# Whole-unit maxima and another split of the query/key preparation in a grouped attention on one core

### What is the reference?

```python
def _L0_attn_b_ref(x, ln_scale, ln_bias, Wq, Wkv, qn_scale, qn_bias, kn_scale, kn_bias, Wout):
    DIM_HEAD, HEADS, GROUPS = 64, 16, 4
    ...
    xn = _layernorm(x, ln_scale, ln_bias)
    q = (xn @ Wq).reshape(b, n, HEADS, d).transpose(0, 2, 1, 3)
    k, v = jnp.split(xn @ Wkv, 2, axis=-1)
    ...
    q = _layernorm(q, qn_scale, qn_bias)
    k = _layernorm(k, kn_scale, kn_bias)
    qg = q.reshape(b, g, hg, n, d)
    dots = jnp.einsum('bghqd,bgkd->bghqk', qg, k) * scale
    attn = jax.nn.softmax(dots, axis=-1)
    out = jnp.einsum('bghqk,bgkd->bghqd', attn, v)
    return out.transpose(0, 3, 1, 2, 4).reshape(b, n, g * hg * d) @ Wout
```

### Which lines change?

The maximum of a unit is taken by one reduction over 1024 columns in place of two over 512, and TensorE waits for the whole unit before it where it waited for the same half. The combine of a window's partial maxima is an elementwise maximum of two tensors in place of a reduction over four. The affine step of each query or key block (scale and bias) goes from ScalarE to VectorE, after unit 13 (first block) or 15 (second block). Of the four high copies of a query block ScalarE makes three, now after the exponential of unit 0 of the next window, and VectorE makes the fourth; both subtractions and this copy come after unit 1, where they came after units 1 and 2. For a key block the high copy comes after the exponential of unit 14, where it came after 13, and the subtraction stands before the reduction of unit 15, where it stood after it.

```diff
--- before.py
+++ after.py
@@ -177,7 +177,7 @@
         KA = [sb(f"KA{i}", [128, S], F32R, mem) for i in range(2)]
         KB = [sb(f"KB{i}", [66, S], F32R, mem) for i in range(2)]
         Vb = [sb(f"Vb{i}", [128, NCH, 64], F32, mem) for i in range(2)]
-        b_pmax = sb("b_pmax", [128, 32, 4], F32, mem)
+        b_pmax = sb("b_pmax", [128, 32, 2], F32, mem)
         b_nmax = sb("b_nmax", [128, 32], F32, mem)
         b_hi = sb("b_hi", [8, 128], F32R, mem)
         b_lo = sb("b_lo", [8, 128], F32R, mem)
@@ -1613,18 +1613,14 @@
         def act_head_high(act, head):
             kind, i, b = head
             normed_r, cols = normed[:, columns_of(head)], block_columns(b)
-            col = 4 if kind == "k" else 2
-            act.wait_ge(s["ln_half"], norms_to(head))
-            act.activation(normed_r, normed_r, ACT.Identity, scale=b_cols[:, col:col + 1],
-                           bias=b_cols[:, col + 1:col + 2]).then_inc(s["ln_done"], 1)
             act.wait_ge(s["ln_done"], norms_to(head))
             if kind == "k":
                 act.activation(KA[i % 2][:, cols], normed_r, ACT.Copy).then_inc(s["b_khi"], 1)
             else:
                 for hh in range(2):
-                    for q in (QA, QB):
-                        act.activation(q[i % 2][hh][0:64, cols], normed_r[64 * hh:64 * hh + 64, :], ACT.Copy)\
-                           .then_inc(s["b_qhi"], 1)
+                    act.activation(QA[i % 2][hh][0:64, cols], normed_r[64 * hh:64 * hh + 64, :], ACT.Copy)\
+                       .then_inc(s["b_qhi"], 1)
+                act.activation(QB[i % 2][1][0:64, cols], normed_r[64:128, :], ACT.Copy).then_inc(s["b_qhi"], 1)
 
         def pool_head(pool, head):
             r = nth(head) % 4
@@ -1649,7 +1645,13 @@
             dve.wait_ge(s["ln_centred"], norms_to(head))
             dve.tensor_tensor(normed[:, cols], centred[:, cols], o, ALU.mult).then_inc(s["ln_half"], 1)
 
-        def dve_head_low(dve, head, both=(0, 1)):
+        def dve_head_affine(dve, head):
+            cols, col = columns_of(head), 4 if head[0] == "k" else 2
+            dve.wait_ge(s["ln_half"], norms_to(head))
+            dve.tensor_scalar(normed[:, cols], normed[:, cols], b_cols[:, col:col + 1], b_cols[:, col + 1:col + 2],
+                              ALU.mult, ALU.add).then_inc(s["ln_done"], 1)
+
+        def dve_head_low(dve, head):
             kind, i, b = head
             normed_r, cols = normed[:, columns_of(head)], block_columns(b)
             if kind == "k":
@@ -1657,32 +1659,33 @@
                 dve.tensor_tensor(KB[i % 2][0:64, cols], normed_r[0:64, :], KA[i % 2][0:64, cols].bitcast(F32),
                                   ALU.subtract).then_inc(s["b_klo"], 1)
             else:
-                for hh in both:
-                    dve.wait_ge(s["b_qhi"], START + 4 * (NB * i + b) + 2 * hh + 2)
+                high = START + 3 * (NB * i + b)
+                for hh in range(2):
+                    dve.wait_ge(s["b_qhi"], high + (3 if hh else 1))
                     dve.tensor_tensor(QA[i % 2][hh][64:128, cols], normed_r[64 * hh:64 * hh + 64, :],
                                       QA[i % 2][hh][0:64, cols].bitcast(F32), ALU.subtract).then_inc(s["b_qlo"], 1)
-
-
-        def pe_max_unit(pe, pair, n, o, ring):
+                dve.tensor_copy(QB[i % 2][0][0:64, cols], QA[i % 2][0][0:64, cols].bitcast(F32))\
+                   .then_inc(s["b_qlo"], 1)
+
+
+        def pe_max_unit(pe, pair, n, o):
 
             i, hh, u = n // 4, n // 2 % 2, n % 2
             par, kv = pair % 2, pair // 2 % 2
             if n % 16 == 0:
                 done = NB * pair + n // 16 + 1
-                pe.wait_ge(s["b_qhi"], START + 4 * done)
-                pe.wait_ge(s["b_qlo"], START + 2 * done)
+                pe.wait_ge(s["b_qhi"], START + 3 * done)
+                pe.wait_ge(s["b_qlo"], START + 3 * done)
                 pe.wait_ge(s["b_zero"], START + 2 * done)
             if n == 0:
                 pe.wait_ge(s["b_klo"], START + NB * (pair // 2 + 1))
-            at = B_UNITS * pair + n - ring
-            for x, a in enumerate((0, 512)):
+            for a in (0, 512):
                 cols = slice(1024 * u + a, 1024 * u + a + 512)
-                if at >= 0 and (ring == 1 or pair == 0):
-                    pe.wait_ge(s["b_max"], START + 2 * at + x + 1)
                 pe.matmul(o[:, a:a + 512], QA[par][hh][:, 128 * i:128 * i + 128], KA[kv][:, cols],
                           start=True, stop=False)
-                pe.matmul(o[:, a:a + 512], QB[par][hh][:, 128 * i:128 * i + 128], KB[kv][:, cols],
-                          start=False, stop=True).then_inc(s["b_s1"], 1)
+                mm = pe.matmul(o[:, a:a + 512], QB[par][hh][:, 128 * i:128 * i + 128], KB[kv][:, cols],
+                               start=False, stop=True)
+            mm.then_inc(s["b_s1"], 1)
 
         def pe_beside(pe, p, n):
 
@@ -1778,8 +1781,10 @@
             pe.wait_ge(s["ln_half"], norms_to(HEADS[2 * NB - 1]))
             for n in range(B_UNITS):
                 pe_beside(pe, FIRST, n)
-                pe_max_unit(pe, 0, n, slot[n % 3], 3)
-            pe.wait_ge(s["b_max"], START + 2 * B_UNITS)
+                if n >= 3:
+                    pe.wait_ge(s["b_max"], START + n - 2)
+                pe_max_unit(pe, 0, n, slot[n % 3])
+            pe.wait_ge(s["b_max"], START + B_UNITS)
 
             def scores(p, n):
                 at = B_UNITS * p + n
@@ -1821,7 +1826,8 @@
 
             def maxima(p, n):
                 if p + 1 < PAIRS:
-                    pe_max_unit(pe, p + 1, n, slot[2], 1)
+                    pe.wait_ge(s["b_max"], START + B_UNITS * (p + 1) + n)
+                    pe_max_unit(pe, p + 1, n, slot[2])
 
             for p in range(PAIRS):
                 for n in range(0, B_UNITS, 2):
@@ -1848,6 +1854,8 @@
             k, w = n % 16, n // 16
             first, second = heads_beside(p, w)
             m, v = maxima_before(p, w), values_beside(p, w)
+            if not before and k == 0 and heads_beside(p, w - 1)[1]:
+                act_head_high(act, heads_beside(p, w - 1)[1])
             if not before and k == 7 and first:
                 act_head(act, first, HEAD)
             if before and k == 8 and second:
@@ -1861,10 +1869,8 @@
                 act.wait_ge(s["b_v"], START + 2 * kv + half + 1)
                 act.activation(Vb[kv % 2][:, 8 * half:8 * half + 8, :].rearrange("p k d -> p (k d)"), HEAD, ACT.Copy)\
                    .then_inc(s["b_vsb"], 1)
-            if not before and k == 13 and first:
+            if not before and k == 14 and first:
                 act_head_high(act, first)
-            if not before and k == 15 and second:
-                act_head_high(act, second)
 
         def act_grouped(act):
             act_norm(act, LN_B)
@@ -1941,18 +1947,15 @@
 
 
         def dve_max_unit(dve, pair, n, o):
-            for x in range(2):
-                u = 2 * (n % 2) + x
-                dve.wait_ge(s["b_s1"], START + 2 * (B_UNITS * pair + n) + x + 1)
-                dve.tensor_reduce(b_pmax[:, n // 2, u:u + 1], o[:, 512 * x:512 * x + 512], AX.X, ALU.max)\
-                   .then_inc(s["b_max"], 1)
+            dve.wait_ge(s["b_s1"], START + B_UNITS * pair + n + 1)
+            dve.tensor_reduce(b_pmax[:, n // 2, n % 2:n % 2 + 1], o[:, :], AX.X, ALU.max).then_inc(s["b_max"], 1)
 
         def dve_combine(dve, m):
             rows = slice(8 * (m % NB), 8 * (m % NB) + 8)
-            dve.wait_ge(s["b_max"], START + 32 * (m + 1))
-            dve.tensor_reduce(b_nmax[:, rows].rearrange("p (h i) -> p i h", h=2),
-                              b_pmax[:, rows, :].rearrange("p (i h) u -> p i h u", h=2), AX.X, ALU.max)\
-               .then_inc(s["b_comb"], 1)
+            dve.wait_ge(s["b_max"], START + 16 * (m + 1))
+            dve.tensor_tensor(b_nmax[:, rows].rearrange("p (h i) -> p i h", h=2),
+                              b_pmax[:, rows, 0].rearrange("p (i h) -> p i h", h=2),
+                              b_pmax[:, rows, 1].rearrange("p (i h) -> p i h", h=2), ALU.max).then_inc(s["b_comb"], 1)
 
         def dve_beside(dve, p, n, before):
 
@@ -1975,17 +1978,22 @@
                        .then_inc(s["b_los"], 1)
                 if k == 13 and first:
                     dve_head_scale(dve, first, HEAD)
-                if k == 15 and second:
-                    dve_head_scale(dve, second, HEAD)
+                if k == 15:
+                    if first:
+                        dve_head_low(dve, first)
+                    if second:
+                        dve_head_scale(dve, second, HEAD)
             else:
-                if k in (1, 2) and heads_beside(p, w - 1)[1]:
-                    dve_head_low(dve, heads_beside(p, w - 1)[1], (k - 1,))
-                if k == 15 and first:
-                    dve_head_low(dve, first)
+                if k == 1 and heads_beside(p, w - 1)[1]:
+                    dve_head_low(dve, heads_beside(p, w - 1)[1])
```

(5 more changed lines are left out.)

### What did one profiled run look like?

One profiled execution on the slowest core, in us unless ns is written; L12 is line 12 of the kernel. 1 busy time (PEld: TensorE's weight loads), 2 busy tenths in 40 slices (PEclk: granted clock), 3 DMA queues, 4 the chain that ended last, 5 costly groups with the idle time before them and its releaser, 6 DMA issues. The chain is left out here.

```text
span 6606.0 us, 186540 instructions
## 1 busy us (share of the span) xinstructions
PE 5876.7 (89%) x75443; PEld 3954.0 (60%) x75443; DVE 4586.9 (69%) x5856; ACT 3394.8 (51%) x4009; POOL 4226.5 (64%) x2048
## 2 busy tenths in 40 slices
PE   8998996888888888879999999999688888888887
PEld 4334334766666666656555555555376666666665
DVE  6345345988888888857656556553388888888886
ACT  1431434666666666633444434443366666666664
POOL 0000005888888888833777777778788788888884
PEclk6665667999999999989999999999899999999999
DMA  0000002222222222210000000000122222222221
GB/s 24 1 1 2 1 1 57 62 71 73 66 64 67 70 64 64 63 28 1 1 1 1 1 1 1 1 1 1 35 62 73 63 70 62 73 65 68 64 66 48
DMA packets 187705, 254.28 MB, mean 38 GB/s; under 512 B 60348, under 2 KB 81336, under 8 KB 186680
## 3 DMA queue, kind: packets, MB, share of 16 engines
q1 hardware_dynamic: 186840, 242.02, 14.1%
HBM read 38.98 MB, written 1.57 MB: 6 GB/s over the span
## 5 line engine op out<-in xcount | busy, mean ns | idle before, releaser
L1937 POOL TENSOR_TENSOR XB<-XB,Pb 128x1024 f32<-128x1024 f32 x448 | 1070.1, 2389 | 338.6 <-ACT Pb L1897 297.7
L909 POOL TENSOR_TENSOR sin_qk<-raw_qk,rot 128x512 f32<-128x512 f32 x768 | 1002.7, 1327 | 78.5 <-ACT raw_qk L817 48.4
L1947 DVE TENSOR_REDUCE b_pmax<-slot 128x1 f32<-128x512 f32 x1024 | 653.6, 683 | 325.1 <-PE slot L1684 324.1
L1897 ACT ACTIVATE Pb<-slot 128x1024 f32<-128x1024 f32 x512 | 502.6, 1024 | 702.1 <-PE slot L1795 647.9
L925 POOL TENSOR_TENSOR rot_out<-rot_out,sin_qk 128x1024 f32<-128x1024 f32 x192 | 600.4, 3127 | 396.5 <-DVE rot_out L983 395.5
L942 POOL TENSOR_TENSOR inv_norm<-norm2c,minus_half 128x16 f32<-128x16 f32 x192 | 668.2, 3480 | 171.4 <-DVE norm2c L1084 171.1
L282 POOL TENSOR_TENSOR rstd<-variance,minus_half 128x4 f32<-128x4 f32 x20 | 19.8, 1008 | 1075.6 <-DVE variance L291 1075.5
L531 PE MATMUL slot<-w_hi,x_hi 128*128 128x512 f32 x1152 | 543.9, 472 | 69.6 <-POOL w_lo L900 46.7
L782 ACT ACTIVATE qT<-slot 128x1024 f32<-128x1024 f32 x192 | 197.1, 1027 | 745.6 <-PE slot L538 745.6
L938 POOL TENSOR_TENSOR inv_norm<-norm2c,minus_half 128x16 f32<-128x16 f32 x192 | 559.3, 2913 | 0.0
L983 DVE TENSOR_TENSOR rot_out<-slot,rot 128x1024 f32<-128x1024 f32 x384 | 468.8, 1221 | 71.8 <-PE slot L538 41.4
(11 more groups left out here) (212 smaller groups left out, 13260.1 us busy)
## 6 DMA issues: line engine op xcount, KB each, us to landing
VW<-V SPq DMA_DIRECT2D x1152, 128.0 KB
VW<-V SPq DMA_DIRECT2D x768, 64.0 KB
w_raw<-in_Wqkv SPq DMA_DIRECT2D x36, 512.0 KB, 3.6
Wo<-in_Wo SPq DMA_DIRECT2D x12, 512.0 KB, 4.2
W<-in_W SPq DMA_DIRECT2D x12, 341.0 KB, 3.2
consts<-in_shape_constants SPq DMA_DIRECT2D x1, 2436.5 KB, 8.9
QB<-rows_dram SPq DMA_DIRECT2D x128, 2.0 KB
W<-in_W SPq DMA_DIRECT2D x24, 64.0 KB
```

Of the source, the lines that this page charges most:

```text
L909: ins = pool.tensor_tensor(dst[:, :, x, :], src[:, :, 1 - x, :], tab, ALU.mult)
L1897: act.activation(Pb[:, at % B_RING, :], slot[n % 2][:, :], ACT.Exp).then_inc(s["b_exp"], 1)
L1937: pool.tensor_tensor(b_sum[:, window % 2, :], Pb[:, (at - 1) % B_RING, :] if k == 1 else b_sum[:, window % 2, :], Pb[:, at % B_RING, :], A ...
L1947: dve.tensor_reduce(b_pmax[:, n // 2, u:u + 1], o[:, 512 * x:512 * x + 512], AX.X, ALU.max)\
```

### What were the times without the change?

| what | value |
|---|---|
| time, median of 3 (lowest to highest) | 6607.82 us (6607.47 to 6623.91) |
| profiled execution, its time / its span | 6607.82 us / 6606.0 us |
| share of the span busy: TensorE, VectorE, ScalarE, GpSimd | 89%, 69%, 51%, 64% |
| first maxima, without scores | 2985 to about 3090 us |
| loop with maxima | about 3090 to 4546 us |
| 3500 to 4300 us: busy TensorE, VectorE, ScalarE, GpSimd | 799.1, 473.0, 331.4, 586.5 us of 800 |
| granted TensorE clock, 3500 to 4300 us | 1.00 |

### What was predicted before the run?

TensorE was taken to bound the loop and VectorE only the first maxima pass. The terms -9 + 5 + 40 + 12 gave +48 us, shaded to +37, for 6645 us, range 6604 to 6688.

### What happened to the run time?

The kernel now needs 1.4% more time.

The changed kernel takes 6705.92 us (median of 4, 6680.14 to 6715.85), the kernel before 6608.99 us (median of 4 with those beside it). The ratio is 1.0141, 95% interval 1.0124 to 1.0160; by the medians it is 97 us slower. The profiled execution took 6713.21 us, its span is 6711.4 us.

The account below looks back on a forecast made before the run.

Parts of the forecast that it names:

- TensorE sets the pace in the loop: Eight-pair loop: TensorE is busy nearly throughout, so any added wait adds to the time; work taken from ScalarE is worth nothing.
- The whole unit must be reduced, but after an odd unit that fits: Loop: the product tile's first half is free only after all 1024 are reduced; reductions ended near 3604.5, matmuls began at 3605.45.
- The operations are held until GpSimd's addition ends: Loop, small VectorE work before a reduction: a subtraction issued while GpSimd adds took 2.22 us, ending just after the addition.
- The combine (0 to 1 us) and the subtractions (1 to 2 us): Gaps before reductions in 25 query windows: TensorE waits, subtractions including a query-block copy, about 1.6 us each, 40 us.
- 12 us in the 12 windows that prepare a key block: Affine before unit 14's reduction in 12 key windows: may be held beside GpSimd, about 1 us each, 12 us.
- The first pass: First maxima pass, paced by VectorE: 64 units with 1024-wide maxima save about 9 us; four affines and copies give back some 5.
- The sum of 48 us: Whole kernel: -9 + 5 + 40 + 12 = +48 us, shaded to +37 since some operations will meet GpSimd idle.

### Why was the prediction right in direction and in its main mechanism, and wrong in size?

The main cause: in each window (16 units, a unit being the products of 128 queries with 1024 keys and their maximum) the changed kernel puts VectorE operations on SBUF, an elementwise combine and then two subtractions and a copy in one gap, in front of reductions that TensorE waits for. Such an operation, when it meets a running GpSimd addition of 2.4 us, does not end before the addition has ended, and TensorE stands and then, in part of the windows, falls to half clock. With those additions cut to 64 columns in both kernels the change costs 17.6 us in place of 97. With the combine made a reduction again and the subtractions spread over two gaps again, and all else as changed, the kernel is 0.21% slower than before in place of 1.41%.

The prediction said 6645 us, 37 above the kernel before, at most 6688; measured were 6706, 97 above. Point by point:

- TensorE sets the pace in the loop, waits add up, work taken from ScalarE is worth nothing. Right. TensorE was busy 1443.7 of 1445 us in the kernel before. ScalarE's busy time over the whole span fell from 3394.8 to 3337.3 us with no gain to be seen.
- The whole unit must be reduced, but after an odd unit that fits. Right for the tile: in the kernel before with the whole-unit reduction alone TensorE waits for it 0.4 us in all. The prediction stopped there and missed what else hangs on the reduction: the reciprocal behind unit 6 comes 0.39 us later and holds the projection at unit 7. 27 windows make 10.5 us, and that kernel was 0.33% slower than before.
- The operations are held until GpSimd's addition ends. Right. The combine took up to 2.36 us, and 0.16 us as a reduction over the same numbers.
- The combine (0 to 1 us) and the subtractions (1 to 2 us) cost TensorE about 1.6 us in each of 25 windows, 40 us. This is the step that failed. Mean spacings of units 0 to 4 grew by 0.85, 0.36, 1.22 and 0.64 us: 3.07 us a window, 83 us in 27 windows. Part of it is the wait itself, part the clock.
- The clock was not in the sum at all. TensorE ran the loop before at a granted clock of 1.00 without a break; the changed kernel has 51.2 us at 0.50 in it, which is 25.6 us of lost work. Without them the 83 us would be about 57, still 17 above the 40. The middle of the two bounds is 2.0 us, not 1.6, and gives 54 us in 27 windows; so of the 17 us, 10 are that lower value and 4 the two windows more. The combine did not meet GpSimd at a chance moment: the affine in front of it was itself held until an addition ended, so that in 17 of 25 windows the combine began with the next one and took nearly all of it (2.35 us).
- 12 us in the 12 windows that prepare a key block, because the affine (scale and bias) before unit 14's reduction is held. Wrong: the spacings at units 13 to 15 did not change. In 11 of these 12 windows the first block's affine ran beside GpSimd's power of 8 elements and was not held (0.54 us). The second block's affine is held (0.85 to 2.56 us); with the combine as a reduction and the subtractions spread it still is, and the spacings around it are those of before to within 0.12 us.
- The first pass (the first pair's maxima, ahead of the loop) is paced by VectorE, gains 9 us and gives back 5. Wrong: it grew from 97.7 to 102.7 us. The 9 us came from two listed lengths of 0.68 us a unit (681 ns in the trace, though no row given for it shows it), but these overlap: two reductions back to back took 1.29 us. In the pass the 128 reductions were busy 78.9 us and the 64 wide ones 75.6, so 3.3 us were gained, and VectorE as a whole was busy 90.4 us both times. TensorE was the other engine near its limit, busy 96.9 of the 105 us in which VectorE's 96 were read. Its time at half clock in the pass rose from 13.7 to 23.9 us, 5.1 us of lost work, as much as the pass grew. With that lost work taken off, the pass took 90.6 to 91.2 us in seven of the eight kernels run, and 92.4 us in the kernel before with the additions cut.
- The sum of 48 us was lowered to 37, because some operations would meet GpSimd idle. Some did (7 of 25 combines took 0.16 us, 6 of them behind an affine that was held for 2.56 us), but the change went the wrong way: what was left out was larger than what was overstated.

The costs were also taken to be separate terms, and they are not. The combine alone put back gained nothing (ratio 1.0152), nor did the subtractions alone (1.0134); the two together gained nearly all (1.0021). With the combine alone put back, TensorE arrives earlier at the next hold and waits there, in pieces of up to 1.57 us, and more falls of the clock follow: 85.3 us at half clock where the changed kernel had 51.2.

That VectorE and GpSimd exclude each other for whole instructions is also what the Trainium skill says: "SBUF — State Buffer", section "SBUF: two separate sides", describes a pair of ports that they share as an exclusive lock, which the first to start keeps for the whole instruction; an operation of VectorE takes it when it runs in a two-port mode, or when it has two SBUF inputs and GpSimd's instruction reads SBUF. For GpSimd's additions the traces agree: the combine with two SBUF inputs took 2.35 us, the subtractions up to 2.82 us, the one-input copy up to 2.51 us, while the reductions of the same partial maxima took 0.16 us beside the same additions. For GpSimd's power they do not: the affine, which the additions hold, ran in its usual 0.54 us within the 1.64 us of a power, and the measurement decides.

What stays open: whether the same holds would cost as much with TensorE waiting for half a unit only, as in the kernel before, was not tried. With the additions cut, the first pass was 5.1 us and the loop 15.0 us longer; of the latter 10.5 us are at unit 7 and 3.4 us are work lost to 6.8 us at half clock at its start, and why the clock is at half longer in the first pass was not tried. Also, the stretch after the last maxima unit differs by some us between the profiled executions (2061.7 us in the kernel before, 2068.7 in the changed one, up to 2078.1 in the others), which no run here explains. The kernel before became 22 us faster by the cut of the additions alone, of which the loop shows 1.5.

### What carries over to other kernels?

Before a small elementwise operation is put in front of something the busiest engine waits for, look at what GpSimd does at that moment: beside additions of 2.4 us the operation cost what was left of the addition, and not its own length, where a reduction (0.16 us) or an operation with a PSUM input (0.68 us) did not pay that. In a loop that repeats in nearly one phase, reckon with a whole instruction of GpSimd rather than with half of one, above all where one held operation follows another. When an operation will end later, look at everything that waits for it and for what stands behind it. Judge waits together: taking one away may only move the loss to the next. Where the granted clock is 1.00 before, price a repeated TensorE wait above its own length: here the clock's falls added 25.6 us to about 57 of waits. And do not add up listed lengths of operations that overlap.

### What did the runs show of the hardware?

- An elementwise combine of 8 elements per partition took 2.35 us (median) beside GpSimd's additions of 2.4 us and 0.17 us with those additions cut to 0.32 us; VectorE's listed length holds the time for which it is held, and no wait is listed. Where two additions followed each other directly (3664.18 to 3669.30 us with the subtractions spread and the combine as changed), the subtraction issued at 3664.28 was let in between them and ended at 3667.09; the copy behind it was then held by the second one until 3669.58.
- GpSimd's power of 8 elements (1.64 us) did not hold VectorE's affine beside it, in 11 of 11 cases in the changed kernel's loop: 0.54 us, issued at 3636.22, while the power ran from 3635.44 to 3637.08. (Lengths on GpSimd are rough.)
- Waits of TensorE of 1.3 to 2.6 us, in a loop otherwise busy throughout, were followed by a granted clock of 0.50: 12 falls in the changed kernel, 21 with the combine alone put back and 12 with the subtractions alone put back (all after the first 15 us of the loop), each 1.5 to 4.5 us after such a wait began. In the runs without these waits there was no fall in that part of the loop. Of the clock, "TensorE: Matmul & The Clock Gate", section "What's actually happening", in the Trainium skill names two states, a half rate of 1.2 GHz and a full one of 2.4 GHz; the records here show only 0.50 and 1.00.
